# Two layer norms of a decoder layer transposed by DMA in place of TensorE

### What does this kernel compute?

```python
x = x + attn(layernorm(x), Wqkv, Wout, bout)       # 16 heads, relu linear attention
x = x + xattn(layernorm(x), context, mask, Wq, Wk, Wv, Wo)   # softmax over 77 context tokens
x = x + ffn(layernorm(x), w_gate, w_up, w_down)    # activations quantised to 16 bits, weights to 4

# attn:  q, k = relu(q), relu(k);  out = q @ (k^T v) / (q . sum(k) + eps);  out @ Wout + bout
# xattn: softmax(q k^T / sqrt(16)) v @ Wo
# ffn:   gate = qdq(x @ Wg^T);  gate = qdq(gate * q16(sigmoid(gate)));  qdq(gate * qdq(x @ Wu^T)) @ Wd^T
```

### What was edited?

The normalised tiles of the first and the second norm are no longer transposed by TensorE. ScalarE and VectorE write the high and the low f16 half from the untransposed tile (`xn1h`, `xn2h`), and SyncE issues four DMA transposes per batch, which write `xn1T` and `xn2T`, two for each norm. The pick of the context moves from the end of TensorE's body to the place ahead of the denominators, and both key and value tiles come after the weighted sums. The loads, the store of x2, GpSimd's exact keys and several VectorE and ScalarE steps change places with it. In the feed-forward phase the last three levels of the gate that GpSimd made are made by VectorE (`late_levels`), and the integers of the up projection alternate between two sets of buffers. The diff, cut to its core:

```diff
         xn3 = sb("xn3", [P, NT, D], F32)
-        xn1T = [sb(f"xn1T{i}", [P, KC, N], F16) for i in range(2)]
-        xn2T = [sb(f"xn2T{i}", [P, KC, N], F16) for i in range(2)]
+        xn1T = [sb(f"xn1T{i}", [P, NT, KC, P], F16) for i in range(2)]
+        xn1h = [sb(f"xn1h{i}", [P, NT * D], F16) for i in range(2)]
+        xn2T = [sb(f"xn2T{i}", [P, NT, KC, P], F16) for i in range(2)]
+        xn2h = [sb(f"xn2h{i}", [P, NT * D], F16) for i in range(2)]
         xn3T = sb("xn3T", [P, KC, N], F32)
         qT = sb("qT", [P, KC, N], F32)
...
 
+            def first_norm_ready(b):
+
+                sp.wait_ge(a_xn[0], b + 1)
+                sp.wait_ge(v_xl[0], b + 1)
+
+            def transpose_first_norm():
+
+                for half, s in enumerate((d_x1h, d_x1l)):
+                    sp.dma_start_transpose(xn1T[half][:].rearrange("p t k c -> p (t k) c"), xn1h[half][:]).then_inc(s, 16)
+
...
+            def transpose_second_norm(half, s):
+
+                sp.dma_start_transpose(xn2T[half][:].rearrange("p t k c -> p (t k) c"), xn2h[half][:]).then_inc(s, 16)
+
             def body(b, par, h):
+                s = there(b + 1)
+                if there(b + 2) and not only(b, -2):
+                    first_norm_ready(b + 2)
+                    if there(b + 3):
+                        load_ctx(b + 3, 1 - par)
+                    transpose_first_norm()
+                if s:
+                    sp.wait_ge(a_xn[1], b + 2)
+                if there(b + 3) and not only(b, -2):
+                    load_x(b + 3, 1 - par)
+                if s:
+                    transpose_second_norm(0, d_x2h)
+                    sp.wait_ge(v_xl[1], b + 2)
                 if there(b - 1):
-                    sp.wait_ge(v_x2, b)
+                    if not s:
+                        sp.wait_ge(v_x2, b)
                     sp.dma_start(x2_d[b - 1], x2[1 - par][:].rearrange("p t d -> p (t d)")).then_inc(st_x2[1 - par], 16)
-                if there(b + 3) and not only(b, -2):
-                    load_ctx(b + 3, 1 - par)
-                    load_x(b + 3, 1 - par)
+                if s:
+                    transpose_second_norm(1, d_x2l)
                 if there(b - 1):
                     store_xn(b - 1, 1 - par)
...
                                    ALU.mult).then_inc(g_ks, 1)
 
             def exact_keys(b, par):
-                if there(b - 2):
-                    gp.wait_ge(v_xn[2], b - 1)
+                ge(gp, v_x2, b - 1)
                 pool.tensor_tensor(kl[:], kTm[:], kh[:], ALU.subtract).then_inc(g_k, 1)
                 for part, k in enumerate((kh, kl)):
...
...
                     add_bias(b + 1, 1 - par, nth(h, par, 1))
                     score_keys(b + 1, 1 - par)
                     ones_columns(b + 1, 1 - par)
+                    exact_keys(b + 1, 1 - par)
                 if there(b - 1):
                     ln_scale(2, b - 1)
                 if there(b + 1):
-                    exact_keys(b + 1, 1 - par)
                     ln_scale(1, b + 1)
                 if there(b + 3):
...
 
             def low(bank, parts, scale, s):
 
-                vec.scalar_tensor_tensor(out=parts[1][:].rearrange("p k n -> p (k n)"), in0=ps[:, bank, :], scalar=scale,
-                                         in1=parts[0][:].rearrange("p k n -> p (k n)"), op0=ALU.mult,
+                hi, lo = (t[:].rearrange("p k n -> p (k n)" if len(t.shape) == 3 else "p t k c -> p (t k c)") for t in parts)
+                vec.scalar_tensor_tensor(out=lo, in0=ps[:, bank, :], scalar=scale, in1=hi, op0=ALU.mult,
                                          op1=ALU.subtract).then_inc(s, 1)
+
+            def low_first_norm(b):
+
+                dve.wait_ge(a_xn[0], b + 1)
+                ge(dve, d_x1l, 16 * (b - 1))
+                vec.scalar_tensor_tensor(out=xn1h[1][:], in0=xn1[:].rearrange("p t d -> p (t d)"), scalar=NUP, in1=xn1h[0][:],
+                                         op0=ALU.mult, op1=ALU.subtract).then_inc(v_xl[0], 1)
+
+            def low_second_norm(b):
+
+                dve.wait_ge(a_xn[1], b + 1)
+                ge(dve, d_x2l, 16 * b)
+                vec.scalar_tensor_tensor(out=xn2h[1][:], in0=xn2[:].rearrange("p t d -> p (t d)"), scalar=NUP, in1=xn2h[0][:],
+                                         op0=ALU.mult, op1=ALU.subtract).then_inc(v_xl[1], 1)
 
             def at_batch(ap, b):
                 return ap[:, b:b + 1] if isinstance(b, int) else ap[:, bass.ds(b, 1)]
...
                     linear_attention(b + 1)
+                if there(b + 2) and not only(b, -2):
+                    low_first_norm(b + 2)
                 if only(b, 0):
                     spread_levels(2)
                 if only(b, 1):
...
+                if s:
+                    small_values(b + 1, 1 - par)
                 if there(b - 1):
                     dve.wait_ge(v_x2, b)
                     stats(2, b - 1, x2[1 - par])
-                    aggregate(2, b - 1)
-                if only(b, NB):
-                    low_weights(1)
...
                     dve.wait_ge(a_oT, b + 2)
                     low(0, oT, VUP, v_oTl)
+                if there(b - 1):
+                    aggregate(2, b - 1)
                 if only(b, NB - 1):
                     round_levels(0)
...
...
                     dve.wait_ge(v_smx, 2)
                     vec.tensor_scalar(wscale[:], smx[:], 1.0 / WTOP, None, ALU.mult)
                     step(vec.reciprocal(rsm[:], smx[:]))
+                if s:
+                    first_residual(b + 1, 1 - par)
+                    aggregate(1, b + 1)
                 if there(b - 1):
                     normalise(2, b - 1, x2[1 - par], xn3)
                 if only(b, NB - 1):
                     for w in range(3):
                         scale_levels(w)
                 if s:
-                    first_residual(b + 1, 1 - par)
-                    aggregate(1, b + 1)
-                if there(b + 2) and not only(b, -2):
-                    dve.wait_ge(a_xn[0], b + 3)
-                    low(3, xn1T, NUP, v_xl[0])
-                if s:
                     normalise(1, b + 1, x1[1 - par], xn2)
                 if only(b, -1):
                     block_scales(2)
                 if t_:
                     exact_quotient(b)
+                if s:
+                    low_second_norm(b + 1)
+                if t_:
+                    newton_step(b)
                     cross_attention(b)
+                if there(b - 1):
+                    dve.wait_ge(v_xn[2], b)
+                    vec.tensor_reduce(at_batch(xmax, b - 1), xn3[:], AX.XY, ALU.max, apply_absolute_value=True)
                 if only(b, NB - 1):
                     low_weights(0)
+                if t_:
+                    low_quotient(b)
                 if there(b + 3):
                     dve.wait_ge(ld_x[1 - par], 16 * nth(h, par, 3))
                     stats(0, b + 3, xin[1 - par])
-                if s:
-                    dve.wait_ge(a_xn[1], b + 2)
-                    low(3, xn2T, NUP, v_xl[1])
-                if there(b - 1):
-                    dve.wait_ge(v_xn[2], b)
-                    vec.tensor_reduce(at_batch(xmax, b - 1), xn3[:], AX.XY, ALU.max, apply_absolute_value=True)
-                if t_:
-                    low_quotient(b)
                 if there(b + 3):
...
+
+            def high_first_norm(b):
+
+                act.wait_ge(v_xn[0], b + 1)
+                ge(act, d_x1h, 16 * (b - 1))
+                sc.activation(xn1h[0][:], xn1[:].rearrange("p t d -> p (t d)"), ACT.Copy, scale=NUP).then_inc(a_xn[0], 1)
+
+            def high_second_norm(b):
+
+                act.wait_ge(v_xn[1], b + 1)
+                ge(act, d_x2h, 16 * b)
+                ge(act, v_xl[1], b)
+                sc.activation(xn2h[0][:], xn2[:].rearrange("p t d -> p (t d)"), ACT.Copy, scale=NUP).then_inc(a_xn[1], 1)
 
             def exponentials(b, c):
...
                     act.wait_ge(p_q, b + 2)
                     ge(act, p_num, b + 1)
                     sc.activation(qT[:].rearrange("p k n -> p (k n)"), ps[:, 2, :], ACT.Relu, scale=1.0 / (WUP * NUP)).then_inc(a_q, 1)
+                if there(b + 2) and not only(b, -2):
+                    high_first_norm(b + 2)
                 if only(b, -1):
                     hide(2, NB // 2)
                 if t_:
...
...
                 if t_:
                     for c in CHUNKS:
                         exponentials(b, c)
-                if there(b + 2) and not only(b, -2):
-                    copy_xn(0, b + 2, 3, xn1T[0], NUP)
                 if only(b, NB):
                     high_weights(1)
-                if there(b - 1):
-                    ge(act, st_xn, 16 * KC * (b - 1))
-                    copy_xn(2, b - 1, 0, xn3T, 1.0)
                 if s:
                     pair_values(b + 1, 1 - par)
                 if t_:
                     quotient(b)
-                if there(b + 2):
-                    keys_and_values(b + 2, 1, 1)
```

(175 more changed lines are left out.)

### Where does the old version spend its time?

One profiled execution on the slowest core, in us unless ns is written; L12 is line 12 of the kernel. 1 busy time (PEld: TensorE's weight loads), 2 busy tenths in 40 slices (PEclk: granted clock), 3 DMA queues, 4 the chain that ended last, 5 costly groups with the idle time before them and its releaser, 6 DMA issues. The chain is left out here.

```text
span 2383.8 us, 62984 instructions
## 1 busy us (share of the span) xinstructions
PE 2318.0 (97%) x21818; PEld 1502.4 (63%) x21818; DVE 2031.8 (85%) x3647; ACT 1283.4 (54%) x2063; POOL 870.3 (37%) x1371
## 2 busy tenths in 40 slices
PE   7999999999999999999998799999999899989999
PEld 5677777777777777777776344444444344458888
DVE  7888888888888888888888788889999999986665
ACT  4555555555555555555554477768888544443332
POOL 4444444444444444444444122226777400000000
PEclk9999999999999999999999799999999999999999
DMA  3111111111111111111110377767989898899996
GB/s 104 44 43 43 43 43 43 43 40 40 43 43 43 43 43 43 43 42 40 42 43 28 115 264 270 267 255 241 295 293 295 279 327 305 303 334 333 331 339 242
DMA packets 165054, 361.50 MB, mean 152 GB/s; under 512 B 17420, under 2 KB 57932, under 8 KB 165017
## 3 DMA queue, kind: packets, MB, share of 16 engines
q1 hardware_dynamic: 141128, 293.11, 36.8%
q10 hardware_dynamic: 23888, 67.91, 7.1%
HBM read 184.79 MB, written 176.16 MB: 151 GB/s over the span
## 5 line engine op out<-in xcount | busy, mean ns | idle before, releaser
L1802 PE MATMUL ps<-R,wh 128*128 (+1 forms) x2304 | 693.2, 380 | 6.3 <-DVE R L1496 4.2
L1802 PE MATMUL ps<-R,wl 128*128 (+1 forms) x1152 | 438.1, 380 | 0.0
L1802 PEld LDWEIGHTS ps<-R,wh 128*128 128x128 f16 x2304 | 225.9, 98 | 291.7 <-issue 16.3
L1877 PE MATMUL ps<-wh,R 128*128 128x256 f16 x1536 | 254.0, 274 | 3.7 <-DVE R L1657 3.7
L1877 PE MATMUL ps<-wl,R 128*128 128x256 f16 x768 | 210.5, 274 | 0.0
L597 DVE TENSOR_REDUCE mtile<-ps 128x16 bf16<-128x1280 f32 x128 | 190.9, 1491 | 11.6 <-PE ps L939 11.4
L1802 PEld LDWEIGHTS ps<-R,wl 128*128 128x128 f16 x1152 | 113.0, 98 | 131.3 <-issue 1.4
L358 POOL TENSOR_TENSOR ve<-mv,epst 128x2 f32<-128x2 f32 x192 | 38.3, 199 | 430.3 <-DVE mv L501 430.3
L1749 ACT ACTIVATE uq<-ps,sc 128x1024 int16<-128x1024 f32 x96 | 106.8, 1113 | 140.3 <-PE ps L1802 127.0
L1764 ACT ACTIVATE R<-R 128x1024 f16<-128x1024 int16 x96 | 94.4, 1046 | 155.7 <-PE ps L1877 146.2
L1877 PEld LDWEIGHTS ps<-wh,R 128*128 128x128 f16 x1536 | 151.1, 98 | 22.1 <-DVE R L1657 3.7
(11 more groups left out here) (238 smaller groups left out, 5461.5 us busy)
## 6 DMA issues: line engine op xcount, KB each, us to landing
gate_scratch<-gs ACTq DMA_DIRECT2D x96, 512.0 KB, 3.1
product_scratch<-gs SPq DMA_DIRECT2D x96, 512.0 KB, 4.4
R<-product_scratch SPq DMA_DIRECT2D x96, 512.0 KB, 6.3
gf<-gate_scratch SPq DMA_DIRECT2D x48, 512.0 KB, 4.9
gs<-gate_scratch SPq DMA_DIRECT2D x48, 512.0 KB, 4.8
level_scratch<-gz SPq DMA_DIRECT2D x96, 256.0 KB, 3.6
xf<-level_scratch SPq DMA_DIRECT2D x96, 256.0 KB, 3.6
xin<-in_x SPq DMA_DIRECT2D x64, 256.0 KB, 2.6
```

The lines of the kernel that those rows point to most:

```text
L1802: last = te.matmul(o, lhs[:, w, col:col + P], tokens(n, k, part), start=(k == 0 and q == 0), stop=(k == KC - 1 and q == 2))
L1877: last = te.matmul(o, lhs[par][:, c0:c0 + P], rhs[:, 2, w0:w0 + D], start=(k == 0 and q == 0), stop=(k == FT - 1 and q == 2))
```

### How fast was the old version?

| | us |
|---|---|
| time, median of 3 runs (2386.15 to 2387.65) | 2387.54 |
| the profiled execution: its own time | 2385.47 |
| the profiled execution: its span | 2383.8 |
| TensorE (PE) busy in the span | 2318.0 |
| VectorE (DVE) busy | 2031.8 |
| ScalarE (ACT) busy | 1283.4 |
| GpSimd (POOL) busy | 870.3 |

### What was expected?

TensorE was taken to bound the attention stage; of 1.0 us a batch taken off it, 0.6 us returns as a wait, so 62 x 0.4 + 2 = 27 us gained: 2360 us, range 2324 to 2420.

### Faster or slower?

Change in run time: +10.0%.

The kernel after took 2626.39 us (median of 4 runs, 2625.1 to 2627.18) against 2386.87 us before (median of 4): a ratio of 1.1003, 95% interval 1.0984 to 1.1022. The change costs 240 us, where 27 us had been forecast as a gain. The profiled execution has a span of 2625.5 us.

A forecast was written before the change was run, and what follows sets the result against it.

The forecast's parts named there:

- When the low half would land: Second norm, attention stage: low half lands at about 822, normalised values complete at 818.37; TensorE wants it 0.45 us after 820.9.
- The copies: Second norm's f16 halves: high half ready near 819.0, low near 819.7, by copies of 0.6 and 0.7 us.
- The queue and the flight: SyncE's queue: four transfers at about 0.4 us each, last issued near 820.5; plain ones land 1.7 and 2.0 us after issue.
- What the wait costs: TensorE in attention: 0.6 us of the 1.0 us saved a batch comes back as a wait for the low half.
- the likeliest case: Whole kernel: 27 us gained, 2360 us; faster given chance 0.58.
- the slower case: Transposes need over 1 us more than plain transfers; queries 0.6 us later in 62 batches, about 2425 us; slower 0.35.
- What the removed transposes give: TensorE in attention: four first-norm transposes, about 0.45 us, and four second-norm ones, 0.57 us, go: 1.0 us a batch.
- the pick's move: TensorE's context pick in attention only moves, with no gain or cost counted for it.
- The feed-forward phase: Last gate levels move from GpSimd to VectorE; TensorE hardly waits for them, so a gain of 2 us.
- The limit of the stage before: Attention stage: TensorE sets the time, busy for 1196.43 of 1200 us, VectorE only for 1032.51.

### Why was the prediction wrong?

The prediction had TensorE as the limit of the attention phase, freed of 1.0 us of transposes a batch, and 0.6 us of that handed back as a wait for the second norm's low half: 2360 us, 27 us faster. The kernel took 2626 us.

- **Main cause.** The second norm's transposed halves reach TensorE so late that it idles 156 us in all (1.31 us for the high and 0.86 us for the low half in the batch read, 2.2 us together), and behind this idling it runs at half its clock for a while, which costs another 1.66 us. Two runs show it by number. With the x load taken out from ahead of the two transposes and the x2 store out from between them, so that the low half came 1.09 us sooner, the waits halved, the clock stayed full and the kernel took 2458 us, 168 us less. With the halves as late as ever but TensorE kept busy by products that nothing reads, the clock stayed full and it took 2527 us, 99 us less. And with the second norm transposed on TensorE again and the x load issued early, the kernel took 2387.3 us, the time of before.
- **When the low half would land: this step failed by its size.** The prediction put it 3.6 us behind the end of the normalising, and TensorE's wait at 0.6 us a batch; it was 5.6 us (919.03 to 924.62), and the two waits took 2.2 us. The copies were right: the halves were ready 0.66 and 1.39 us behind it, 0.6 and 1.3 us had been said. The queue and the flight were wrong, by about 1.0 us each: the low half's transpose started 3.1 us behind the normalising where 2.1 had been said, and was usable 2.5 us later where 1.5 had been said. All four transfers were sized at 0.4 us, by plain ones. The x load and the x2 store took 0.37 and 0.41 us, but a transpose held the queue for 1.19 to 1.23 us, and its half was usable 2.5 to 2.9 us after its start, where a plain transfer of 128 KB lands after 1.8 us in this run.
- **What the wait costs: this step was missing.** The prediction counted a wait at its own length. The clock that falls behind it, 1.66 us in 62 batches or 103 us, stood in no term. Neither the likeliest case nor the slower one (2425 us, by transposes that need over 1 us more than plain transfers) had it; the slower case named the late transposes rightly, but its price of 0.6 us a batch was a sixth of the 3.8 us measured.
- **What the removed transposes give: less than said, as the pick's move was put at nothing.** With only the first norm's four taken off TensorE and no late half (the second norm's transposes back on TensorE, the x load early), a batch went from 20.09 to 20.02 us, 0.07 us for the 0.45 us forecast. The prediction said that the context's pick, four small products of TensorE, only moves. But from the first key-value sum to the next query products it takes 1.65 us before, with the pick, and 1.66 us in that run, without it: there the pick had filled a wait for VectorE's second residual and masked sums. In its new place it takes 0.50 us of its own, as much as the first norm's transposes left. This is read from the traces; no run puts the pick back.
- **The feed-forward phase** was to gain 2 us; it took 1036.6 us in place of 1035.3, no gain.
- **The limit of the stage before** was read rightly: TensorE was busy for 1196 of 1200 us. But a stage that is full because each late result is just covered has no slack for a result that comes later.

The Trainium skill, Advanced Engine Details and Errata, X-Bar Transpose (TRN2), says that "TRN2 transpose DMAs are as fast as regular DMAs". This trace differs for a single transfer of this size: 1.2 us in the queue against 0.4, and 2.6 us from issue to landing against 1.8 (medians). The measurement decides. The Trainium skill, VectorE: DVE Perf Modes, The three transpose paths, puts a 128x128 bf16 transpose at 390 ns on TensorE and 1309 ns by DMA; the trace agrees in the direction, as four f32 transposes took TensorE 0.60 us in the kernel before, and the transfer of one half 2.6 us to landing in the kernel after.

### What carries over to other kernels?

Work that leaves the busiest engine is worth its time only if the result comes back on time: before moving an operand's production to a transfer, write down when the last input is ready, everything that the queue issues ahead, the queue time of this kind of transfer, and its landing, and compare that with the moment at which the busy engine reaches it. Keep plain transfers that nobody waits for yet out from ahead of and between two urgent ones; here that alone was worth 168 us. A step that fills a wait costs nothing where it stands, and its whole length where it is moved to. Where TensorE has to wait, price the wait by the rows behind it as well, since its clock may fall there.

### What did the runs show of the hardware?

- In the kernel after, a DMA transpose of the second norm (128x512 f16) holds its queue for 1.21 us in the median (1.19 to 1.27), a plain transfer of 128 or 256 KB for 0.37 to 0.43 us in the median. The issue view of the kernel after (KB where known, median us from issue to landing):

```profile
xn_scratch<-xn3T SPq DMA_DIRECT2D x6, 128.0 KB, 1.8
...
xn1T<-xn1h SPq DMA_TRANSPOSE x6, 2.4
xn2T<-xn2h SPq DMA_TRANSPOSE x6, 2.6
```

- Transposes move in small packets: those under 512 B rose from 17,420 to 155,595, about 540 for each of some 254 transposes.
- TensorE's granted clock fell to 0.50 behind two waits of 1.31 and 0.86 us; it stayed at 1.00 behind waits of 0.37 and 0.71 us, behind a single one of 1.34 us (second norm back on TensorE, 911 to 915 us), and where 16 products filled the two long waits. The Trainium skill, TensorE: Matmul & The Clock Gate, What's actually happening, has 1.2 GHz as the rate of an idle TensorE; the trace agrees with it at 0.50 behind the waits.
